# Graph attention layer: maxima by scans over edges in transposed order, pairs of 256 edges, queries as three bf16 parts, sums in a ring of blocks

### Which function is being tuned?

```python
edge_index_t = jnp.stack([src, dst], axis=1)
h = jnp.maximum(_layernorm(x), 0.0)
x = x + h_of_neighbours_summed(h, weight, edge_weight, src, dst)   # layer 0
h = jnp.maximum(_layernorm(x), 0.0)                                # layer 1
q, k, v = (feats @ Wq.T + bq), (feats @ Wk.T + bk), (feats @ Wv.T + bv)  # split into 8 heads
qe = q[:, c, :]; ke = k[:, r, :]; ve = v[:, r, :]       # c: destination, r: source of each edge
sim = jnp.einsum('hed,hed->eh', qe, ke) * scale
m = jax.ops.segment_max(sim, c, num_segments=bs)
p = jnp.exp(sim - m[c])
s = jax.ops.segment_sum(p, c, num_segments=bs)
agg = segment_sum((p / s[c]) * ve, c)
x = x + (agg @ Wo.T + bo)
```

### What was edited?

Visits become pairs: 782 pairs of 256 edges, visited once for each block of destinations, 879 pair visits or 1758 tile visits, in 110 windows of 16. The maxima are now found along the transposed order alone, head and tile on the partitions: two scans within each tile, one-partition scans over the ends of the 16 tiles, and two more scans with the limits so found, between two transposes. q is stored as three bf16 parts, and TensorE spreads it with three bf16 matmuls for each tile; the transposed one-hot matrix comes from a row of destinations that a DMA broadcasts, by one comparison, and no longer from TensorE and ScalarE. The two tiles of a pair are summed in PSUM and added to the block once. The sums live in a ring of 8 blocks, which DMAs write to DRAM when a block ends; the end stage reads them back. Of 16 tiles VectorE weights 6, ScalarE 8 and GpSimd 2. The preparation of the loop is rewritten for pairs, and the middle stage splits q (ScalarE two copies, GpSimd two subtractions for each block).

```diff
+T2 = (T + 1) // 2
+W2 = 16
+NW2 = -(-2 * (T2 + NB - 1) // W2)
+J2 = NW2 * W2
+C2 = -(-J2 // P)
+R2 = C2 * P
...
-        acc = sb(top, "acc2", [P, NB, NH, 33])
...
+            qs = sb(stack, "qs", [P, NQO, 3, D], BF16)
...
+                    if G + 4 <= t < NB + G + 4:
+                        b = t - G - 4
+                        e.wait_ge(S("b_q1"), b + 1)
+                        if b >= NQO:
+                            e.wait_ge(S("b_q3"), b - NQO + 1)
+                        e.tensor_tensor(qr[:, b % NQO, :], qo[:, b % NQO, :], qs[:, b % NQO, 0, :],
+                                        ALU.subtract).then_inc(S("b_r1"), 1)
+                    if t >= G + 6:
+                        b = t - G - 6
+                        e.wait_ge(S("b_q2"), b + 1)
+                        e.tensor_tensor(qs[:, b % NQO, 2, :], qr[:, b % NQO, :], qs[:, b % NQO, 1, :],
+                                        ALU.subtract).then_inc(S("b_q3"), 1)
...
+                    if G + 3 <= t < NB + G + 3:
+                        b = t - G - 3
+                        e.wait_ge(S("b_out"), 2 * b + 1)
+                        if b >= NQO:
+                            e.wait_ge(qw.sem(b), qw.value(b - NQO))
+                        e.copy(qs[:, b % NQO, 0, :], qo[:, b % NQO, :]).then_inc(S("b_q1"), 1)
+                    if G + 5 <= t:
+                        b = t - G - 5
+                        e.wait_ge(S("b_r1"), b + 1)
+                        e.copy(qs[:, b % NQO, 1, :], qr[:, b % NQO, :]).then_inc(S("b_q2"), 1)
 
...
+            acc = sb(stack, "acc2", [P, RB, NH * 33])
...
+            def on_dve(Q):
+
+                return 2 - Q % 2
+
...
+                    for j in range(4 * h, 4 * h + 4):
+                        e.wait_ge(S("l_add"), j + 1)
+                        e.dma_start(accd[bass.ds(own[j % 4] * P, P), :],
+                                    acc[:, bass.ds(slot[j % 4], 1), :].rearrange("p a d -> p (a d)"),
+                                    cond=end[j % 4], bounds_check="skip_entire_dma").then_inc(flushed.sem(j), 16)
+
...
+                def weigh(Q):
+                    w, s = Q // 4, 4 * Q + 3
+                    e.wait_ge(S("l_pp"), w + 1)
+                    if Q >= 2:
+                        e.wait_ge(S("l_summed"), 2 * Q - 2)
+                    e.tensor_tensor(pv[:, s % 8, :].rearrange("p (h d) -> p h d", h=NH),
+                                    kv[:, s % NK, D:KVW].rearrange("p (h d) -> p h d", h=NH),
+                                    pp[:, w % 2, :, s % W2:s % W2 + 1].to_broadcast([P, NH, 33]), ALU.mult).then_inc(
+                        S("l_wpool"), 1)
+
+                for s in range(J2 + 36):
+                    if s % 8 == 0 and s >= 40:
+                        weigh(s // 4 - 9)
+                    if s >= J2:
+                        continue
+                    if s >= NK and s % 4 == 0:
+                        wait_weighed(e, (s - NK) // 4)
+                    e.indirect_dma_start(kv[:, s % NK, :], None, kvt, bass.IndirectOffsetOnAxis(
+                        ap=sI[:, s:s + 1], axis=0)).then_inc(kvs.sem(s), 16)
...
+                        j = 2 * Q + i // 2
+                        if i % 2 == 0:
+                            e.wait_ge(qs.sem(j), qs.value(j))
+                        for f in range(3):
+                            m = e.matmul(psum[Q % 2 * 2 + i // 2][:, i % 2 * D:(i % 2 + 1) * D],
+                                         lhsT=OT[:, w % 2, Q % 4 * 4 + i, :],
+                                         rhs=qb[:, bass.ds(slot[j % 4], 1), f * D:(f + 1) * D].rearrange(
+                                             "p a d -> p (a d)"), start=(f == 0), stop=(f == 2))
+                    m.then_inc(S("l_expanded"), 1)
...
+                    j, w = 2 * Q + i, Q // 4
+                    if i == 0:
+                        e.wait_ge(S("l_of"), w + 1)
+                        wait_weighed(e, Q)
+                    if j >= 2:
+                        e.wait_ge(S("l_add"), j - 1)
+                    for k in (2 * j, 2 * j + 1):
+                        m = e.matmul(psum[6 + i][:, 0:NH * 33], lhsT=Of[:, w % 2, k % W2, :], rhs=pv[:, k % 8, :],
+                                     start=(k % 2 == 0), stop=(k % 2 == 1))
+                    m.then_inc(S("l_summed"), 1)
+
+                expand(0)
+                for w in range(NW2 + 2):
+                    v = w - 1
+                    on = 0 <= v < NW2
+
+                    if on:
+                        e.wait_ge(S("l_red"), 4 * v + 4)
+                        if v:
+                            e.wait_ge(S("l_rescale"), v)
+                        e.transpose(psum[4][:, 0:P], sims[:, v % 2, :, :].rearrange("p h j -> p (h j)"),
+                                    ident[:, :]).then_inc(S("l_ts"), 1)
+                    expand(4 * w + 1)
+                    agg(4 * w - 7, 0)
+                    agg(4 * w - 7, 1)
+                    if on:
+                        e.wait_ge(S("l_fw1"), v + 1)
+                        e.wait_ge(S("l_bw1"), v + 1)
+                        if v:
+                            e.wait_ge(S("l_pp"), v)
+                        e.matmul(psum[5][0:1, 0:P], lhsT=sc1[:, 1, 0:1], rhs=ident[:, :], start=True, stop=True)
+                        e.matmul(psum[5][0:1, P:2 * P], lhsT=sc1[:, 0, P - 1:P], rhs=ident[:, :], start=True,
+                                 stop=True).then_inc(S("l_tops"), 1)
+                    expand(4 * w + 2)
+                    agg(4 * w - 6, 0)
+                    if on:
+                        e.wait_ge(S("l_side"), 2 * v + 2)
+                        for i in range(2):
+                            m = e.matmul(psum[4][:, P + i:P + i + 1],
+                                         lhsT=sides[:, i, :, :].rearrange("a h j -> a (h j)"), rhs=ones[0:1, 0:1],
+                                         start=True, stop=True)
+                        m.then_inc(S("l_sides"), 1)
+                    agg(4 * w - 6, 1)
+                    if on:
+                        e.wait_ge(S("l_dd"), v + 1)
+                        e.transpose(psum[5][:, 2 * P:3 * P], dd[:, :], ident[:, :]).then_inc(S("l_td"), 1)
+                    expand(4 * w + 3)
+                    if on:
+                        e.wait_ge(S("l_fa"), v + 1)
+                        e.wait_ge(S("l_of"), v + 1)
+                        e.matmul(psum[4][:, P + 8:P + 16], lhsT=ones[0:1, :], rhs=ones[0:1, 0:NH], start=True,
+                                 stop=False)
+                        e.matmul(psum[4][:, P + 8:P + 16], lhsT=Of[0:1, v % 2, 0, :], rhs=x0[0:1, 2, :], start=False,
+                                 stop=True).then_inc(S("l_factor"), 1)
+                    agg(4 * w - 5, 0)
+                    agg(4 * w - 5, 1)
+                    expand(4 * w + 4)
+                    agg(4 * w - 4, 0)
+                    agg(4 * w - 4, 1)
+
...
+                def weigh(Q):
+                    if not 0 <= Q < NQD:
+                        return
+                    w = Q // 4
+                    for i in range(on_dve(Q), on_dve(Q) + 2):
+                        s = 4 * Q + i
+                        e.wait_ge(S("l_pp"), w + 1)
+                        if Q >= 2:
+                            e.wait_ge(S("l_summed"), 2 * Q - 2)
+                        for h in range(NH):
+                            e.activation(pv[:, s % 8, h * 33:h * 33 + 33],
+                                         kv[:, s % NK, D + h * 33:D + h * 33 + 33], ACT.Copy,
+                                         scale=pp[:, w % 2, h, s % W2:s % W2 + 1]).then_inc(S("l_wact"), 1)
+
+                for w in range(NW2 + 2):
+                    v = w - 1
+                    on = 0 <= v < NW2
+                    weigh(4 * w - 6)
+                    if on:
+                        if v:
+                            e.wait_ge(S("l_run"), 2 * v)
+                        e.activation(ab[:, :, :, :], abrow[:, v, :, :].rearrange("a (i x) k -> a i x k", x=1).to_broadcast(
+                            [1, 2, NH, W2 + 1]), ACT.Copy).then_inc(S("l_ab"), 1)
+                        e.wait_ge(S("l_begun"), 2)
+                        e.wait_ge(S("l_tops"), v + 1)
+                        e.copy(tops[:, :].rearrange("a (i x) -> a i x", i=2)[:, :, 0:PH].rearrange(
+                            "a i (h k) -> a i h k", h=NH)[:, :, :, 0:W2],
+                            psum[5][0:1, 0:2 * P].rearrange("a (i h j) -> a i h j", i=2, h=NH)).then_inc(
+                            S("l_top"), 1)
+                    weigh(4 * w - 5)
+                    if on:
+                        e.wait_ge(S("l_sides"), v + 1)
+                        if v:
+                            e.wait_ge(S("l_bw2"), v)
+                        e.copy(lim[:, :], psum[4][:, P:P + 2]).then_inc(S("l_lim"), 1)
+                        e.wait_ge(S("l_y0"), v + 1)
+                        if v:
+                            e.wait_ge(S("l_fa"), v)
```

(234 more changed lines are left out.)

767 lines of the change are left out of this document (311 added, 456 removed).

### What does the profiler show before the change?

How to read it: one execution, slowest core, us unless ns; L and a number is a source line. 1 busy time by engine, 2 the same in 40 slices (tenths; PEclk the granted TensorE clock), 3 DMA queues, 4 the chain that set the end, 5 groups by cost and what they waited for, 6 DMA issues and landing times. The chain is left out here.

```text
span 6857.0 us, 110765 instructions
## 1 busy us (share of the span) xinstructions
PE 5116.5 (75%) x24547; PEld 4122.9 (60%) x24547; DVE 4223.9 (62%) x12913; ACT 2336.5 (34%) x7627; POOL 4982.4 (73%) x4231
## 2 busy tenths in 40 slices
PE   1466666565665666666489699999999999999997
PEld 1354444444444454454356388878788778778775
DVE  3643333333333333333345399999999999999985
ACT  0422222222222222222122255555555555555542
POOL 0688888888888888888521488888888887888850
PEclk6677777777777777777689799999999999999989
DMA  9877777777777777777776366666666666666644
GB/s 337 199 107 107 105 108 104 107 105 107 105 107 105 105 107 105 108 104 105 202 242 219 119 164 166 167 168 167 168 169 168 168 169 169 170 171 170 172 128 141
DMA packets 592117, 1013.79 MB, mean 148 GB/s; under 512 B 68018, under 2 KB 434812, under 8 KB 591479
## 3 DMA queue, kind: packets, MB, share of 16 engines
q0 software_dynamic: 374128, 666.57, 51.6%
q1 hardware_dynamic: 202277, 285.12, 13.7%
q10 hardware_dynamic: 15074, 54.95, 2.0%
HBM read 871.92 MB, written 339.18 MB: 177 GB/s over the span
## 5 line engine op out<-in xcount | busy, mean ns | idle before, releaser
L637 POOL DMA_INDIRECT sums<-mtw,posIw x1660 | 2601.5, 1567 | 603.6 <-issue 446.5
L671 PE MATMUL ps<-h,wf 128*128 x3320 | 1338.9, 574 | 1151.9 <-ACT wf L696 1151.9
L1157 POOL DMA_INDIRECT kv<-kvt,sI x1660 | 1694.2, 1021 | 458.4 <-issue 304.7
L671 PEld LDWEIGHTS ps<-h,wf 128*128 128x128 f32 x3320 | 912.9, 288 | 1412.9 <-issue 1233.1
L705 ACT COPY mtw<-ps 128x512 f32<-128x512 f32 x830 | 485.7, 585 | 2340.3 <-DMA sums<-mtw,posIw 2274.8
L759 DVE TENSOR_TENSOR posIw<-step,sT 128x8 int32<-128x8 f32 x208 | 34.7, 167 | 1802.7 <-DMA sums<-mtw,posIw 1802.3
L1211 PE MATMUL ps<-qb,OT 128*128 x3320 | 964.3, 416 | 3.7 <-DMA qb<-qt 2.1
L1221 PE MATMUL ps<-pv,Of 128*128 128x264 f32 x3320 | 957.7, 413 | 1.5 <-DVE acc L1401 1.3
L1312 ACT ACTIVATE pv<-kv,pp 128x33 f32<-128x33 f32 x3312 | 727.8, 309 | 313.8 <-PE ps L1221 313.8
L655 PEld LDWEIGHTS ps<-Mw,Oh 128*128 128x128 f32 x3320 | 612.8, 260 | 233.2 <-issue 179.6
L1401 DVE TENSOR_TENSOR acc<-acc,ps 128x264 f32 x1660 | 703.6, 424 | 57.4 <-PE ps L1221 18.9
(11 more groups left out here) (171 smaller groups left out, 5783.8 us busy)
## 6 DMA issues: line engine op xcount, KB each, us to landing
qb<-qt SPq DMA_DIRECT2D x1660, 128.0 KB
ints<-srows SPq DMA_DIRECT2D x208, 512.0 KB
sums<-zero ACTq DMA_DIRECT2D x72, 704.0 KB, 18.6
part<-sums SPq DMA_DIRECT2D x56, 896.0 KB, 9.6
sums<-mtw,posIw POOLq DMA_INDIRECT x1660, 3.8
kv<-kvt,sI POOLq DMA_INDIRECT x1660, 3.8
kvt<-kvo SPq DMA_DIRECT2D x98, 260.0 KB, 2.2
x1t<-x SPq DMA_DIRECT2D x14, 896.0 KB, 10.7
```

Source lines behind the costliest of these rows:

```text
L637: e.indirect_dma_start(sums[j % NS], bass.IndirectOffsetOnAxis(ap=posI[:, j // W % 3, j % W:j % W + 1], axis=0), mt[:, j % NM, :], None, c ...
L671: m = e.matmul(psum[2 + q % 4][:, j % 2 * D:j % 2 * D + D], lhsT=BT[:, g % 3, j % 4, :], rhs=h[:, bass.ds(own[j % 4], 1), :].rearrange("p ...
L1157: e.indirect_dma_start(kv[:, j % NK, :], None, kvt, bass.IndirectOffsetOnAxis(ap=sI[:, j:j + 1], axis=0)).then_inc(kvs.sem(j), 16)
```

### How long did it take before?

| | |
|---|---|
| time, median of 3 (range) | 6849.93 us (6848.54 to 6850.72) |
| profiled execution: time, span | 6858.78 us, 6857.0 us |
| mean granted TensorE clock | 0.831 |
| busy over the whole span | PE 5116.5 us, DVE 4223.9 us, ACT 2336.5 us, POOL 4982.4 us |
| layer 0 (200 to 3400 us), busy | PE 59%, DVE 39%, POOL 82%; granted clock 0.73 |
| middle stage (3400 to 3800 us), busy | PE 89%, DVE 51%; granted clock 0.90 to 0.93 |
| attention loop (4200 to 6200 us), busy | PE 96%, DVE 94%, POOL 81%, ACT 52%; granted clock 0.97 |
| end stage (6700 to 6857 us), busy | PE 73%, DVE 59%; granted clock 1.00 |

### What did the forecast say?

VectorE was to bound the attention loop: 22 us plus 2 us of waits, times 110 windows, 2640 us, 86 less; the middle stage gives some 10 more. Forecast 6755 us, range 6560 to 7010 (8 times in 10).

### Did it help?

Slower: a run takes 4.6% more time than it did.

The kernel after takes 7168.01 us (median, 7152.03 to 7175.51) against 6851.23 us, a ratio of 1.0458 (95% interval 1.0446 to 1.0469): 4.6% slower, where a gain of about 1.4% was forecast. The profiled execution spans 7164.8 us against 6857.0.

A forecast was written before the change was run, and what follows sets the result against it.

The forecast's parts named there:

- VectorE becomes the limit, with about 22 us of work per window of 16 tiles: Attention loop: VectorE replaces TensorE as the limit, its additions, products, reductions, weights, scans and comparisons taking about 22 us pipelined.
- TensorE at 15 to 18 us, GpSimd 20.5, ScalarE 19: Attention loop: forecast time of the three other engines per window of 16 tiles, with TensorE no longer the limit.
- the lower clock: Attention loop: TensorE, idle between pieces of work, was feared to drop its clock, a window then taking 27 us.
- I add 2 us of waits: 24 us: Attention loop: allowance for four nearly equal engines and one chain through them; 110 windows make 2640 us, 86 less.
- The other side: Attention loop: strongest case against the forecast, 27 us a window and near 7080 us; slower overall had chance 0.35.
- an exposed chain: Attention loop: in-order work from scans over TensorE and ScalarE to the weights, not hidden; a window takes 27 us.
- The middle stage gives 10 us, the other stages cancel: Outside the loop: middle stage gains some 10 us as its stores no longer hold VectorE; preparation and end about cancel.

### Why was the prediction wrong?

The main cause is one position in TensorE's instruction order. A window's 16 tiles pass in four groups of four. The kernel after makes TensorE transpose dd (the scores less their maxima, which VectorE must finish first), and then spread the next group's queries, ahead of the third group's sums, although what these sums need is ready earlier. VectorE stands 5.1 us for sums in each window of 27.6 us, 4.2 us of it for these in the one window that was laid out by its timelines. With only these sums moved ahead the kernel took 6755.5 us instead of 7168.0, which is 1.4% faster than the kernel before (6848.5 beside it) where the change as made is 4.6% slower. So the whole loss, and more, hangs on this order.

Point by point:

- **VectorE becomes the limit, with about 22 us of work per window of 16 tiles.** The size was right: VectorE worked 0.794 of 27.63 us, which is 21.9 us. Products and reductions took 1.21 us each, as forecast from those half as wide. Among the other pieces errors cancelled, which is luck: the weights took 2.3 us instead of 4, the two scans on one partition 1.5 instead of 0.8, the eight additions 3.9 instead of 3.4. The price for the weights came from rows in which each of VectorE's weightings lay partly beside one of GpSimd's and took 0.91 to 1.38 us (4400 to 6400 us of the kernel before); it is 0.717 us in the kernel after. That VectorE would be the limit was wrong also with the order mended, as the next point shows.
- **TensorE at 15 to 18 us, GpSimd 20.5, ScalarE 19.** They were busy 19.5, 19.1 and 15.1 us (0.704, 0.691 and 0.547 of 27.63). TensorE's is high because part of it ran at the lower clock; with the sums moved ahead and a granted clock of 0.92 it was 17.4 us. ScalarE's is low because its 16 pieces of two tiles take 3.51 us together, less than 16 means of 0.308 us. GpSimd's busy time leaves out the pauses of 0.3 us between gathers: with the sums moved ahead it waited for nothing else and still needed 23.9 us a window, so 20.5 was 3.4 us too little, and GpSimd, not VectorE, is the fullest engine.
- **"I add 2 us of waits: 24 us" is the step that failed.** It took the engines' sums as nearly independent and added an allowance, without following the new order. The window was 27.63 us, and VectorE's waits alone were 5.6 us. The excess of 3.6 us over 110 windows is about 400 us, and 6755 us were forecast against 7168 measured. With the one move the window was 23.9 us and the time 6755.5 us, almost the numbers of the forecast, but that is luck, by another route: GpSimd's 23.9 us set it, not VectorE's 22 and an allowance.
- **The other side was named: an exposed chain, the lower clock, 27 us a window and 7080 us.** The size and the lower clock came true, a little worse. The chain that was named, from the scans to the weights, is not where VectorE stood: the third group's weights were ready, and its sums were late. This side lay outside the range, which ended at 7010, and slower as a whole had a chance of 0.35. The orders of both engines stand in the diff, and laying one window out by them shows the third group's additions behind a wait that VectorE itself ends.
- **The lower clock lengthens the waits but is not the origin of the loss.** The spreading behind dd took 2.77 instead of 1.48 us at a granted clock near one half. In that one window the clock had fallen just before the pause for dd, after an earlier pause of 1.73 us, so it is not this one pause that brought it down. With the order kept and the pauses filled with work of no use, the granted clock was 1.00 and the kernel took 6950.6 us. So of the 412 us that the order costs, the fill alone gives back 217; the rest stays while the order stays. The two shares overlap and don't add.
- **The middle stage gives 10 us, the other stages cancel.** The middle stage ended 31 us earlier (its last work is followed by the preparation at 3804.6 instead of 3835.9 us), the preparation took 11 us more, and the end stage 14 us more, in which VectorE first waits 14.2 us for DMAs. Together that is 6 us gained, near the forecast 10 by larger terms that cancel.

What remains open is what the transposed maxima, the pairs and the bf16 spreading are each worth; no run took them apart. With the order mended, GpSimd's gathers and weights follow each other without waits, a window in 23.9 us, and an earlier comparison on VectorE changed nothing (6761.4 us). That the gathers are the next limit is read from this trace; no run made them shorter.

### What carries over to other kernels?

When a change takes work away from two engines that hand results to each other, lay out one period by the order of both queues, not by their busy sums: ask of each wait whether work behind it is already ready. Work that waits for nothing belongs ahead of an instruction that waits for the very engine that needs it. If two full engines both become part idle while the period grows, look for such a pair of waits; and look at TensorE's granted clock there. Here it fell from 0.96 to 0.79 in the loop, and filling the pauses gave back 217 of 412 us.

### Not expected of the hardware

A gather of GpSimd takes about 0.95 us (median 0.947) and at most 3.01 us. The long one comes once a window, while VectorE compares two fp32 tensors of 2048 elements in SBUF (all 72 of the long ones between 4400 and 6400 us), as GpSimd's and VectorE's timelines of the kernel after show:

```profile
5018.29 1.24 POOL L1395 DMA_INDIRECT kv<-kvt,sI  x1 [2.30 <-ACT pv L1501]
5019.84 3.01 POOL L1395 DMA_INDIRECT kv<-kvt,sI  x1 [0.30 <-issue]
5024.61 0.94 POOL L1395 DMA_INDIRECT kv<-kvt,sI  x1 [0.30 <-issue]
```
```profile
5019.74 2.28 DVE L1610 TENSOR_TENSOR Of<-iota,dl 128x2048 f32<-128x2048 f32 x1
```

It goes the other way too: a scan of 136 elements on one partition took 0.72 us on average where GpSimd's weighting fell on the same moments (for all 72), and 0.419 us with the third group's sums moved ahead, where the weighting fell elsewhere (for all 84). The groups of the kernel after, and of the one with these sums moved:

```profile
L1642 DVE TENSOR_TENSOR_SCAN runs<-ab,tops 1x136 f32<-1x136 f32 x72 | 51.9, 720 | 0.0
```
```profile
L1642 DVE TENSOR_TENSOR_SCAN runs<-ab,tops 1x136 f32<-1x136 f32 x84 | 35.2, 419 | 0.0
```

The Trainium skill, page "SBUF — State Buffer", section "Who interferes with whom", says that a VectorE instruction with two SBUF inputs contends with a GpSimd instruction that reads SBUF, since its second input comes through the read interface that they share. Both pairs above agree with it by their times (3.01 against 0.95 us, 0.720 against 0.419 us); no run here tested it by itself. In particular, no run shows that the gather is slowed through its row numbers, which lie in SBUF.
